# Weight means, norm, index scores and first queries re-staged in a fused two-layer kernel

### Which function is being tuned?

```python
x = x + attn0(ln(x))        # one head of 128: softmax(q k^T / sqrt(128)) v, then Wo, bo
x = x + ffn0(ln(x))         # W = base + mean(|w - base|) * sign(w - base) for w1, w3 (1792 x 512) and w2 (512 x 1792)
                            # out = (silu(h W1^T) * (h W3^T)) W2^T
x = x + attn1(ln(x))        # low-rank q (192) and kv (64), 32 heads, rope on 64 columns
#   index scores: sum over 16 heads n of iw[q, n] * relu(iq[q, n] . ik[k]); causal; top 128 keys of each query
#   softmax over those keys alone
x = x + ffn1(ln(x))         # x W^T + bias + mean of 8 rank-16 adapters
```

### What was edited?

- Feed-forward and norm: the sum of magnitudes of w1 and w3 is reduced before the attention's last query tile is transposed; the mean of w2 is taken in the feed-forward's seventh group, and 16 chunks are processed in its first six. Tiles 0 to 3 are normed under the attention's last value product, tiles 4 to 7 after it; the transposes of w2 move to the last seven groups, two to each. The barrier is gone.
- Index scores: ScalarE rectifies in place in PSUM, and VectorE reads them there. A bank is free for new scores once VectorE has accumulated it; before, once ScalarE had copied it.
- Pairs: eight in the index stage and eight in the tail (before ten and six); inputs in two slots and loaded two pairs ahead; the tail's pairs alternate between banks 4, 5 and 6, 7.
- First queries: made after the tail's second pair into banks 0 to 3, rotated after the top-8 rounds 3, 5, 7 and 9 (before the last four).

```diff
     RING.append((_slot, _users[-1] if _users else None, len(_users)))
+DOWN_CHUNKS = {0: 2, 1: 3, 2: 3, 3: 3, 4: 3, 5: 2}
+W2_FROM = NI // 2
...
-PAIR_AT = {21: 0, 24: 1, 27: 2, 30: 3, 32: 4, 35: 5, 37: 6, 40: 7, 42: 8, 44: 9}
+PAIR_AT = {24: 0, 28: 1, 32: 2, 34: 3, 37: 4, 39: 5, 42: 6, 44: 7}
 LATER = len(PAIR_AT)
+TAIL_ORDER = [(_step[0], int(_step[1:])) for _step in
+              "P8 P9 A0 P10 L0 P11 A1 P12 L1 P13 A2 P14 L2 P15 A3 L3".split()]
+ROTATE_AFTER = {10: 0, 12: 1, 14: 2, 15: 3}
+ROTATE_ROUND = {3: 0, 5: 1, 7: 2, 9: 3}
...
+        def norm_buf(l, t):
+            return xn1[:, t % 4, :] if l == 1 else xn_t[:, t % 2, :]
+
+        def norm_bank(l, t):
+            return ps[:, t % 2 if l != 1 else t if t < 4 else 6 + t % 2, :]
 
...
-                reach(sp, pr_t, 2 * j)
-                reach(sp, pr_pe, j)
-                sp.dma_start(qb_raw[:, 0, :], qb[0:P, ds(j * 2 * QKD, 2 * QKD)]).then_inc(pr_ldq, 16)
-                sp.dma_start(qb_raw[0:QR - P, 1, :], qb[P:QR, ds(j * 2 * QKD, 2 * QKD)]).then_inc(pr_ldq, 16)
-                sp.dma_start(kvb_raw[:], kvb[:, ds(j * 512, 512)]).then_inc(pr_ldq, 16)
-                reach(sp, pr_mm, j)
-                sp.dma_start(ow_raw[:], ow[ds(j * 256, 256), :].rearrange("(a p) n -> p a n", p=P)).then_inc(pr_ldo, 16)
+                slot = j % 2
+                reach(sp, pr_t, 2 * (j - 1))
+                reach(sp, pr_pe, j - 1)
+                sp.dma_start(qb_raw[:, slot, 0, :], qb[0:P, ds(j * 2 * QKD, 2 * QKD)]).then_inc(pr_ldq[slot], 16)
+                sp.dma_start(qb_raw[0:QR - P, slot, 1, :], qb[P:QR, ds(j * 2 * QKD, 2 * QKD)]).then_inc(pr_ldq[slot], 16)
+                sp.dma_start(kvb_raw[:, slot, :], kvb[:, ds(j * 512, 512)]).then_inc(pr_ldq[slot], 16)
+                reach(sp, pr_mm, j - 1)
...
+            for m in range(2):
+                sp.wait_ge(pr_st[m], 48)
+            sp.wait_ge(ix_acc, 7 * IDXH)
+            load_wq(0)
+            load_wq(1)
             for j in range(LATER, PAIRS):
-                if j + 1 < PAIRS:
-                    load_pair(j + 1)
+                if j + 2 < PAIRS:
...
+            for kind, i in TAIL_ORDER:
+                if kind == "P":
+                    split_pair(i)
+                elif kind == "A":
+                    rotate_add(0, i)
+                else:
+                    rotate_lo(0, i)
+            for k in range(NK):
...
-                    weight_chunk()
+                    if i in (4, 5):
+                        weight_chunk()
                 elif kind == "O":
+                    if i == 1:
+                        act.activation(table[:, 0:1], ones[:, 0:1], ACT.Sqrt)
+                        sqrt(1, 4)
+                        weight_hi(0, 0)
+                        weight_hi(0, 1)
                     act.wait_ge(at_o, i + 1)
                     act.activation(oT[:, 0, :], ps[:, 6, :], COPY).then_inc(at_ohi, 1)
-                else:
-                    weight_chunk()
-            sqrt(1, NT)
-            norm_hi(1, weight_chunk)
-            while chunks:
-                weight_chunk()
-            act.drain().then_inc(wt_tot, 1)
-            meet(act, 1)
-
-            def weight_hi(g, k):
-                act.wait_ge(ff_tr, 3 * g + k + 1)
-                act.activation(wc_h[:, g % 2, k, :], ps[:, 4 + k, :], COPY).then_inc(ff_hi, 1)
-
-            def weight_down(g):
-                act.wait_ge(ff_tr, 3 * g + 3)
-                act.activation(w2_chunk(g), ps[:, 6, :].rearrange("p (c n) -> p c n", c=NK), COPY).then_inc(ff_w2, 1)
+                    if i == 0:
...
+                for _ in range(DOWN_CHUNKS.get(g, 0)):
+                    weight_chunk()
+                if g >= W2_FROM:
+                    weight_down(2 * (g - W2_FROM))
+                    weight_down(2 * (g - W2_FROM) + 1)
+            down_hi(0)
             for g in range(1, NI):
                 down_hi(g)
-            act.activation(table[:], ones[:, 0:1], ACT.Sqrt)
...
             def index_relu(step):
                 for n, t in index_tiles(step):
-                    w = (t + 1) * P
                     act.wait_ge(ix_s, n + 1)
-                    reach(act, ix_acc, slot_free(n))
-                    act.activation(relu_slot(n, w), two_banks(score_bank(n), w), ACT.Relu).then_inc(ix_r, 1)
...
+            pair_transposed(LATER)
             for j in range(LATER, PAIRS):
-                pair_transposed(j)
+                if j + 1 < PAIRS:
+                    pair_transposed(j + 1)
                 pair_evict(j)
                 pair_hi(j)
+                if j in ROTATE_AFTER:
+                    rotate_hi(0, ROTATE_AFTER[j])
...
+                if kind == "O" and i == 1:
+                    dve.wait_ge(wt_tot, 1)
+                    means(0, 0, NI)
+                    effective(0, 0)
+                    means(1, NI, 2 * NI)
+                    effective(0, 1)
+                    half_norm(1, 0)
+                    for t in range(4):
+                        norm_scale(1, t)
+                    weight_lo(0, 0)
+                    weight_lo(0, 1)
...
+            half_norm(2, 4)
+            for t in range(4, NT):
+                norm_scale(1, t)
+                if t >= 5:
+                    norm_lo(1, t - 1)
+            effective(1, 0)
+            norm_lo(1, NT - 1)
+            effective(1, 1)
...
+                if g == W2_FROM - 1:
+                    dve.wait_ge(wt_tot, 2)
+                    means(2, 2 * NI, WCHUNKS)
+                if W2_FROM - 1 <= g < NI - 1:
+                    effective_down(2 * (g - W2_FROM + 1))
+                    effective_down(2 * (g - W2_FROM + 1) + 1)
             for g in range(1, NI):
...
-                        dve.tensor_scalar(acc_of(t), relu_slot(n, (t + 1) * P), w, None, ALU.mult).then_inc(ix_acc, 1)
+                        dve.tensor_scalar(acc_of(t), score(n, t), w, None, ALU.mult).then_inc(ix_acc, 1)
                     else:
                         dve.wait_ge(ix_acc, n - len(tiles) + 1)
-                        dve.scalar_tensor_tensor(acc_of(t), relu_slot(n, (t + 1) * P), w, acc_of(t), ALU.mult, ALU.add)\
+                        dve.scalar_tensor_tensor(acc_of(t), score(n, t), w, acc_of(t), ALU.mult, ALU.add)\
                             .then_inc(ix_acc, 1)
 
...
-                if step >= STEPS - 4:
-                    rotate(0, step - STEPS + 4)
+                if step - 2 * IDXH in ROTATE_ROUND:
+                    rotate(0, ROTATE_ROUND[step - 2 * IDXH])
...
+                if kind == "T" and i == 7:
+                    pe.wait_ge(wt_abs, 2 * NI)
+                    pe.wait_ge(at_x, 3)
+                    pe.matmul(ps[:, 7, 0:2 * NI], ones[:], absum[:, 0:2 * NI], start=True, stop=True).then_inc(wt_tot, 1)
...
+                        if i == 1 and k == 5:
+                            transposes(0, 0)
+                            transposes(0, 1)
                         last = mm3(pe, ps[:, 6, :], v_h[:, k, :], v_l[:, k, :], pTx_h[:, k, :], pTx_l[:, k, :],
                                    k == 0, k == NT - 1)
                     last.then_inc(at_o, 1)
+                    if i == 1:
+                        for t in range(4):
+                            norm_tile(1, t)
                 else:
...
+            project(0, 0, 0, ff_gate)
+            project(0, 1, 0, ff_up)
+            for t in range(4, NT):
+                norm_tile(1, t)
+            transposes(1, 0)
+            project(0, 0, 1, ff_gate)
+            transposes(1, 1)
+            project(0, 1, 1, ff_up)
+            for g in range(1, NI):
                 for k, done in ((0, ff_gate), (1, ff_up)):
                     if g + 1 < NI:
                         transposes(g + 1, k)
+                    if k == 1 and g >= W2_FROM:
+                        transposes_down(2 * (g - W2_FROM))
+                        transposes_down(2 * (g - W2_FROM) + 1)
                     for half in range(2):
                         project(g, k, half, done)
-                if g + 1 < NI:
-                    transposes(g + 1, 2)
+                if g == W2_FROM - 1:
+                    pe.wait_ge(wt_abs, WCHUNKS)
+                    pe.matmul(ps[:, 7, 2 * NI:WCHUNKS], ones[:], absum[:, 2 * NI:WCHUNKS], start=True, stop=True)\
...
-                    reach(pe, ix_r, slot_free(n))
+                    reach(pe, ix_acc, slot_free(n))
...
-            for j in range(LATER, PAIRS):
-                pair_transposes(j)
-                pair_products(j)
...
+            pair_transposes(LATER)
+            for j in range(LATER, PAIRS):
+                if j + 1 < PAIRS:
+                    pair_transposes(j + 1)
+                pair_products(j)
+                if j == LATER + 1:
+                    pe.wait_ge(hd_wz, 1)
+                    pe.wait_ge(ix_qlo, STEPS)
+                    for i in range(4):
+                        queries(0, i)
...
```

(170 more changed lines are left out.)

196 lines of the change are left out of this document (89 added, 107 removed).

### Where does the old version spend its time?

How to read it: one execution, slowest core, us unless ns; L and a number is a source line. 1 busy time by engine, 2 the same in 40 slices (tenths; PEclk the granted TensorE clock), 3 DMA queues, 4 the chain that set the end, 5 groups by cost and what they waited for, 6 DMA issues and landing times.

```text
span 1541.0 us, 21306 instructions
## 1 busy us (share of the span) xinstructions
PE 1342.3 (87%) x7142; PEld 1113.8 (72%) x7142; DVE 1159.7 (75%) x2239; ACT 826.0 (54%) x1796; POOL 655.4 (43%) x620
## 2 busy tenths in 40 slices
PE   2864899999997899996466999999999999999977
PEld 1653688888787777764245788888888888888866
DVE  5644534324559799999957998998988899888864
ACT  3575322223245557664224777676677666766731
POOL 2433000000026656754133666655556555566612
PEclk9986799999999989996557999999999999999998
DMA  6544000000021235733630000000000000000011
GB/s 213 175 150 127 0 1 0 1 19 1 24 71 56 78 91 183 224 113 130 192 127 27 13 26 6 23 26 27 27 27 27 27 26 27 26 27 15 22 54 55
DMA packets 83722, 95.59 MB, mean 62 GB/s; under 512 B 11680, under 2 KB 59296, under 8 KB 83104
## 3 DMA queue, kind: packets, MB, share of 16 engines
q1 hardware_dynamic: 83616, 94.24, 19.2%
HBM read 75.34 MB, written 18.87 MB: 61 GB/s over the span
## 4 chain that ended last, share of the span: by engine, by line
PE 62%; DVE 25%; ACT 4%; issue 4%; DMA 2%; POOL 1%; DVEq 1%; SPq 1%; ACTq 0%; POOLq 0%
PE ps L318 15%; PE ps L320 14%; PE ps L319 14%; PE ps L1615 8%; DVE acc L1224 6%; DVE top L1235 3%; PE ps L1635 3%; PE ps L1634 3%; DVE acc L1238 3%; DVE rop L1247 2%; DVE xn_l L1289 2%; DVE rop L1245 1%; PE ps L1403 1%; DVE pm L1277 1%; DVE rop L1246 1%
## 5 line engine op out<-in xcount | busy, mean ns | idle before, releaser
L662 POOL TENSOR_SCALAR pm<-pm,smx 128x128 f32<-128x128 f32 (+7 forms) x256 | 189.6, 749 | 212.2 <-DVE smx L1283 212.2
L915 ACT ACTIVATE pm<-pm,smx 128x128 f32<-128x128 f32 (+7 forms) x256 | 197.3, 772 | 35.2 <-DVE smx L1277 33.5
L1277 DVE CUSTOM_DVE_ANT_0 pm<-ps,mbias 128x128 f32<-128x128 f32 (+7 forms) x256 | 191.5, 752 | 28.9 <-PE ps L320 14.2
L1615 PE MATMUL ps<-ident,pm 128*128 128x128 f32 x1152 | 175.0, 277 | 10.1 <-DVE xn_l L1289 4.7
L921 ACT ACTIVATE xn_h<-ps 128x512 fp32r<-128x512 f32 (+3 forms) x256 | 128.7, 512 | 85.3 <-PE ps L1615 82.2
L1289 DVE TENSOR_TENSOR xn_l<-ps,xn_h 128x512 fp32r<-128x512 f32 (+3 forms) x256 | 144.5, 587 | 26.3 <-ACT xn_h L921 25.2
L318 PE MATMUL ps<-latT_l,qc_h 128*128 128x512 f32 (+3 forms) x384 | 142.8, 372 | 21.1 <-POOLq L309 12.1
L1615 PEld LDWEIGHTS ps<-ident,pm 128*128 128x128 f32 x1152 | 132.1, 141 | 36.2 <-issue 12.9
L1224 DVE SCALAR_TENSOR_TENSOR acc<-relu,iw,acc 128x768 f32<-128x768 f32 (+4 forms) x105 | 128.6, 1270 | 10.3 <-ACT relu L833 9.8
L320 PE MATMUL ps<-latT_h,qc_h 128*128 128x512 f32 (+3 forms) x384 | 133.9, 349 | 0.0
L319 PE MATMUL ps<-latT_h,qc_l 128*128 128x512 f32 (+3 forms) x384 | 133.6, 348 | 0.0
(11 more groups left out here) (254 smaller groups left out, 3730.8 us busy)
## 6 DMA issues: line engine op xcount, KB each, us to landing
iwq_raw<-in_L_attn_idx_wq_w SPq DMA_DIRECT2D x48, 256.0 KB, 3.7
ow_raw<-in_L_attn_o_w SPq DMA_DIRECT2D x16, 512.0 KB, 4.0
base<-in_L_ffn_mean_w SPq DMA_DIRECT2D x28, 256.0 KB, 3.0
wring<-in_L_ffn_w SPq DMA_DIRECT2D x24, 256.0 KB, 3.3
wuvo<-wf_h SPq DMA_DIRECT2D x8, 512.0 KB, 4.8
wuvo<-pr_hl SPq DMA_DIRECT2D x8, 512.0 KB, 4.6
wuvo_h<-wuvo SPq DMA_DIRECT2D x16, 256.0 KB, 2.6
wuvo_l<-wuvo SPq DMA_DIRECT2D x16, 256.0 KB, 2.9
```

Source lines behind the costliest of these rows:

```text
L662: pool.tensor_scalar(pm[:, i % 4, 0:w], pm[:, i % 4, 0:w], smx[:, 32 + i:33 + i], 0.0, ALU.mult, ALU.add).then_inc(hd_p, 1)
L915: act.activation(pm[:, i % 4, 0:w], pm[:, i % 4, 0:w], ACT.Exp, bias=smx[:, i:i + 1], scale=-1.0, accum_out=smx[:, 16 + i:17 + i]).then_in ...
L1277: dve.tensor_tensor_reduce(out=pm[:, i % 4, 0:w], in0=two_banks(2 * (i % 2), w), in1=mbias[:, TRI[t]:TRI[t + 1]], scale=1.0, scalar=3.0 * BIG,
L1615: done = pe.transpose(ps[:, 4 + i % 2, tile(k)], pm[:, tq % 4, tile(4 * c + k)], ident[:])
```

### How long did it take before?

| What | us |
| --- | --- |
| median of 3 runs (lowest, highest) | 1542.14 (1538.58, 1542.16) |
| profiled execution's own time | 1542.84 |
| its span | 1541.0 |
| TensorE busy | 1342.3 |
| VectorE busy | 1159.7 |
| ScalarE busy | 826.0 |
| GpSimd busy | 655.4 |

### What was predicted before the run?

The prediction took three stretches on the chain as the bound, front, index stage and tail, none of them TensorE at its peak: 20 + 26 + 17 = 63 us off 1542, so 1479 us, 1460 to 1508 us in 8 cases of 10.

### Faster or slower?

The edit saved 3.2% of the run time.

| What | before | after |
| --- | --- | --- |
| median, us (4 runs each) | 1540.97 | 1491.81 |
| lowest to highest, us | 1538.58 to 1542.16 | 1491.29 to 1492.27 |
| ratio, 95% interval | | 0.9683 [0.9666, 0.9700] |
| span of the profiled execution, us | 1541.0 | 1489.9 |
| VectorE busy, us | 1159.7 | 1113.9 |

The account below looks back on a forecast made before the run.

Parts of the forecast that it names:

- three terms: Whole kernel: front 20 us, index stage 26 us and tail 17 us, 63 us off 1542.
- the tail's: Tail: queries early and loads two pairs ahead save 16 us, and 1 us of the rotation's end.
- the front's: Attention to feed-forward: 13 of 27 us hidden, and 7 us from 13 weight chunks fewer in the attention.
- a little over half of the 46 us: Index stage: accumulate 0.43 us cheaper, 46 us over 105; 26 us counted because TensorE's next scores wait for the accumulate.
- Two pairs fewer in this stage help: Index stage: fewer pairs of weights there were said to help; no size given.
- The scores' shorter lead: Index stage: scores two tiles ahead starve VectorE some 2 us in each of 48 steps, about 1556 us; slower: chance 0.04.
- the second step: Attention ahead of the front: 13 weight chunks fewer on busy ScalarE, 7 us more.
- The first step: Between attention and feed-forward: norm tiles, means and first transposes under the last product hide 13 of 27 us.
- Its first half: Tail: making the queries early removes VectorE's 16.0 us wait for the first queries.
- VectorE's top-8 rounds as the bound: Tail: with queries early and loads two pairs ahead, only these rounds remain as bound, 16 us saved.
- eight pairs instead of six fit beside them: Tail: two more pairs of weights were said to fit beside VectorE's top-8 rounds, at no counted cost.

### Why was the prediction right, and where a step of it missed?

The forecast was 1479 us in 1460 to 1508; the kernel took 1491.8 instead of 1541.0. The direction was right for its main reason, one of its three terms, the tail's, was mis-sized by 11 us, and the front's was right in sum by luck, not in its parts.

**Main cause: the accumulate of the index scores no longer collides with GpSimd.** Before, it read two SBUF operands and took 1270 ns on average; after, it reads the scores from PSUM and takes 889. The forecast priced it by the heads' masked maximum, which also reads PSUM and SBUF, at 840 ns, and took a little over half of the 46 us as on the path: 26 us. The index stage became 26.8 us shorter. With the scores rectified in place in PSUM and read there, and nothing else changed, the kernel took 1510.8 us, 28 us less than the kernel before. With the SBUF operands kept and GpSimd's subtractions of the query weights cut to a sixteenth of their columns instead, it took 1511.2 us and the accumulate 979 ns. In the kernel before, an accumulate of 1,024 columns took 1.27 us with no GpSimd instruction beside it and 2.28 on average with one; from PSUM it took 1.27 either way. So the forecast had the right price, from an operation that happens to read one SBUF operand only; the mechanism behind it, which it did not name, is that the accumulate waited for GpSimd and GpSimd for it. The Trainium skill, "SBUF — State Buffer", "Who interferes with whom", states it (DVE is VectorE): "A DVE instruction with two SBUF inputs contends with a GpSimd instruction that reads SBUF". The traces agree: the same two accumulates took 4.77 us beside a GpSimd subtraction and 2.33 us without one.

**"Two pairs fewer in this stage help": no help seen.** Pairs are the products of two heads' weights. With ten of them left in the index stage and the scores alone changed the stage took 233.7 us, in the changed kernel with eight 237.0. The pairs' loads and buffers differ too, so what costs the 3 us stays open.

**The scores' shorter lead, named as the way to a slower kernel:** it exists and is small. VectorE's idle time ahead of the accumulates rose from 10.3 to 24.3 us, 14 us in all, where 2 us in each of 48 steps would have been 96. Part of the 14 comes with any faster accumulate: with GpSimd's work cut and the lead kept, the idle time was 13.3 us.

**Front: 13 us hidden under the last value product and 7 us from fewer of ScalarE's weight chunks in the attention, together 20.** The sum came out, 20.1 us up to the end of the feed-forward, but by luck: the second step failed. The attention itself did not shorten: its loop per query tile takes 6.14 us before and after, and it ended 1.0 us earlier, within what two traces of the same code differ by. In that loop ScalarE alternates an exponential, a chunk and the copies. The chunks that the change took out stood behind the copies, where ScalarE would have waited for VectorE's maximum anyway; it idled 0.91 us there before and 2.23 after. The ones kept stand between exponential and copies, in the loop. Moved behind the copies, they gave a loop of 4.62 us and 1486.0 us for the whole, 4 us less than the change by the ratios. A busy engine on the chain was read as if each of its instructions were on the chain. The first step held: with the hidden part put back behind the attention the kernel took 1502.4 us, 12 us more, and the feed-forward's first multiply came 11.6 us later. The missing 7 us came from behind the attention: 17.6 us came off between its last product and the feed-forward's first multiply, more than was forecast for that stretch, and 1.5 in the feed-forward. The forecast had looked at 27 us of that stretch, from 143 to 170 us; the whole, from 136, was 34. Chunks, a barrier and the norm in one piece are gone from it, and which of them gave how much was not taken apart.

**Tail: 16 us and 1 us forecast, 5.7 measured. This is the term that was mis-sized.** Its first half happened: VectorE's wait of 16.0 us for the queries went, and VectorE was done 83.1 us after the last accumulate instead of 100.3, the 17 us of the forecast. But the heads start after a barrier, and before the change that fell 1.6 us behind VectorE, after it 13.0 us behind. So "VectorE's top-8 rounds as the bound" was wrong, because "eight pairs instead of six fit beside them" was never added up. In the middle of the tail a pair took 9.5 us, since its load stood behind a store that waited for GpSimd, and behind the last pair came the final block's weights and a store of 5.9 us ahead of the barrier. With the stores issued one pair later a pair took 8.0 us there, all eight 61.4 instead of 66.5, and the kernel 1484.8 us. With the final weights' store left out too, which the final block needs, the heads started 0.1 us after VectorE and the kernel took 1479.0 us. That this is the forecast's number is chance: it is the time of a kernel that lacks a step.

The heads gave back 1.2 us; the cause stays open.

### What carries over to other kernels?

Where VectorE and GpSimd both work from SBUF, compare a two-operand VectorE instruction's time with and without a GpSimd instruction beside it: here that was 2.28 against 1.27 us, and one operand left in PSUM removed the gap on both engines. Taking work off an engine of the chain helps only if that instruction stands in the loop; look at what stands right ahead of the wait that ends last. When one engine is named as the new bound of a stage, add up the other chains up to the same barrier, with the transfers at their ends and the order in which one queue issues loads and stores.

### What did the runs show of the hardware beyond what was expected?

- The collision costs GpSimd too: in the index stage its subtraction of 1,024 columns took about 3.0 us on average beside the SBUF accumulates and 2.38 after, that of the query weights 1579 and 1296 ns.
- Read from PSUM or from SBUF, the undisturbed accumulate takes the same: with 1,024 columns 1.27 us from SBUF in the kernel before and 1.27 from PSUM with that part of the change alone. The mean of 889 ns belongs to one trace, in which VectorE's top-8 operations were 2% longer too; in the traces of four variants with the same accumulates it was 874 to 875.
- VectorE's top-8 operations, with one SBUF operand, were not stretched: their means were 810 and 805 ns in the kernel before, and the same with GpSimd's query-weight subtractions cut to a sixteenth.
